# Gram setup amid the sort, both layer norms applied on ScalarE as scale and bias, and TensorE's step in another order

**Profiler page.** One profiled execution on the slowest core, in us unless ns is written; L12 is line 12 of the kernel. 1 busy time (PEld: TensorE's weight loads), 2 busy tenths in 40 slices (PEclk: granted clock), 3 DMA queues, 4 the chain that ended last, 5 costly groups with the idle time before them and its releaser, 6 DMA issues. The chain is left out here.

```text
span 1115.6 us, 15948 instructions
## 1 busy us (share of the span) xinstructions
PE 765.8 (69%) x4636; PEld 628.1 (56%) x4636; DVE 897.1 (80%) x3029; ACT 419.0 (38%) x1036; POOL 580.8 (52%) x529
## 2 busy tenths in 40 slices
PE   0002688888989977996999999999997212434323
PEld 0002467777777766875888888888885202121123
DVE  7994999996888886999699970388887788989388
ACT  1004677773333333553555555200000312425223
POOL 2000000004777764047777777788888878787400
PEclk9999988898999996997999999855555565665656
DMA  7000101112222212111222220000000111435401
GB/s 247 0 0 14 43 26 41 38 45 53 54 51 56 56 8 12 58 62 48 79 73 70 81 84 9 9 7 7 7 7 8 9 46 38 121 91 152 110 19 38
DMA packets 72794, 55.14 MB, mean 49 GB/s; under 512 B 32534, under 2 KB 65433, under 8 KB 72732
## 3 DMA queue, kind: packets, MB, share of 16 engines
q1 hardware_dynamic: 56204, 48.72, 13.8%
q0 software_dynamic: 16384, 5.54, 6.1%
q10 hardware_dynamic: 144, 0.20, 0.0%
HBM read 36.65 MB, written 17.76 MB: 49 GB/s over the span
## 5 line engine op out<-in xcount | busy, mean ns | idle before, releaser
L563 POOL DMA_INDIRECT sb_arena<-table,sb_arena x384 | 445.9, 1161 | 168.5 <-issue 116.7
L547 POOL DMA_INDIRECT sb_late<-lists,sb_window_at x128 | 127.9, 999 | 298.2 <-DMA lists<-sb_arena 256.5
L743 PE MATMUL ps_four<-sb_late 128*128 128x64 bf16 x1064 | 138.0, 301 | 3.1 <-DVE sb_late L1396 0.3
L1394 DVE TENSOR_TENSOR sb_late<-sb_far_lo,sb_iota_lo 128x1792 bf16<-128x1792 bf16 x76 | 83.1, 1093 | 69.0 <-PE ps_four L743 66.2
L743 PEld LDWEIGHTS ps_four<-sb_late 128*128 128x128 bf16 x1064 | 122.4, 143 | 18.5 <-DVE sb_late L1396 16.9
L716 PE MATMUL ps_four<-sb_we,sb_arena 128*128 128x128 f32 x1024 | 131.9, 282 | 0.0
L716 PEld LDWEIGHTS ps_four<-sb_we,sb_arena 128*128 128x128 f32 x1024 | 119.7, 192 | 14.7 <-issue 14.7
L708 PE MATMUL ps_H<-sb_x2nT,sb_we 128*128 (+1 forms) x512 | 124.6, 388 | 0.0
L931 ACT ACTIVATE sb_arena<-ps_H,sb_be_c 128x256 f32<-128x256 f32 x256 | 107.2, 471 | 30.5 <-PE ps_H L708 28.6
L708 PEld LDWEIGHTS ps_H<-sb_x2nT,sb_we 128*128 128x128 f32 x512 | 95.1, 196 | 11.0
L859 ACT ACTIVATE sb_arena<-sb_arena,sb_owner_mid 128x368 f32<-128x368 f32 x128 | 76.6, 598 | 52.7 <-DVE sb_arena L1124 49.8
(11 more groups left out here) (279 smaller groups left out, 1406.1 us busy)
## 6 DMA issues: line engine op xcount, KB each, us to landing
outputs<-sb_arena SPq DMA_DIRECT2D x24, 512.0 KB, 2.6
sb_arena<-outputs SPq DMA_DIRECT2D x12, 1024.0 KB, 6.2
sb_arena<-in_adj SPq DMA_DIRECT2D x32, 256.0 KB
sb_arena<-table,sb_arena POOLq DMA_INDIRECT x384, 2.8
sb_x2nT<-in_L_ffn_edge_index SPq DMA_DIRECT2D x8, 512.0 KB, 7.7
sb_xs<-in_x SPq DMA_DIRECT2D x32, 128.0 KB, 2.6
out_x<-sb_xs SPq DMA_DIRECT2D x12, 256.0 KB, 2.6
sb_late<-lists,sb_window_at POOLq DMA_INDIRECT x128
```

The costliest lines, as they stand in the source:

```text
L547: pool.indirect_dma_start(bk.bitcast(i32)[:, p * WINDOW:(p + 1) * WINDOW], None, lists, bass.IndirectOffsetOnAxis(ap=window_at[:, p:p + 1] ...
L563: pool.indirect_dma_start(rows[:, g, c, o, :], None, table[0:M, :], bass.IndirectOffsetOnAxis(ap=idxT[:, at:at + 1], axis=0), bounds_check ...
L743: last = nc.tensor.matmul(ps_F, hot_lo[k][:, :, c], hot_hi[k][:, :, c], start=(first and c == 0), stop=(end and c == FB - 1))
L1394: V.tensor_tensor(hot_lo[k], far_lo[:, bass.ds(b * FB, FB)].unsqueeze(1).to_broadcast([P, P, FB]), iota_lo[:, :, :], ALU.is_equal)
```

**Timings so far.**

| what | value |
|---|---|
| time, median of 3 runs | 1115.24 us (1113.79 to 1115.86) |
| profiled execution, time and span | 1117.35 us, span 1115.6 us |
| busy: PE, DVE, ACT, POOL | 765.8, 897.1, 419.0, 580.8 us |
| mean granted TensorE clock, share of full speed | 0.818 |
| first adjacency copy of the graph loop (L1239) | 114.5 us |
| first window fetch of GpSimd (L547) | 264.37 us, after 256.54 us idle |
| last table copy of the graph loop on VectorE (L1259) | 438.57 us |
| first row gather of GpSimd (L563) | 485.85 us, after 51.88 us idle, released by DVE L1366 |
| VectorE splits the expert bias (L1171 to L1175 on 512 columns) | 106.23 to 110.44 us |

**Task.**

```python
x = x + gnn(_layernorm(x), adj, epsilon, W1, b1, rms_weight, W2, b2)
x = x + ffn(_layernorm(x), W_gat, att_src, att_dst, ..., edge_index)

# gnn
agg = epsilon * x + einsum('bnm,bmd->bnd', adjacency, x)
h = einsum('bnd,dh->bnh', agg, W1) + b1                  # 512 wide
h = silu(rmsnorm(h) * rms_weight)
out = einsum('bnh,hd->bnd', h, W2) + b2

# ffn: per node a table row (a_src, a_dst, h of x @ W_gat); per edge a softmax weight over
# the edges of its destination; the sums by destination give the gates of the experts
h = (x_flat @ W_gat).reshape(M, HEADS, NUM_EXPERTS)
e = leaky_relu(a_src[src] + a_dst[dst]); alpha = softmax of e over the edges with equal dst
agg = segment_sum(h[src] * alpha[:, :, None], dst) + b_gat
scores = layernorm(agg) ... mean over heads; top 2 of 4; w = softmax
out = sum over experts of g * (gelu(x @ W1[e] + b1[e]) @ W2[e] + b2[e])
```

**Modification.** Four things are done. The Gram matrix's copy is moved into the middle of the sort, with ScalarE's `w1T` ahead of its first counts, and the split of the expert bias moves from the setup to step 35. VectorE no longer applies the two layer norms: it computes `centre`, minus mean times root, and ScalarE writes `xn` and `x2n` as scale and bias. The copy of the table rows goes to ScalarE, and the mean and variance of both norms lie in one tile. TensorE's step, which ran ... Y, O, R, X, Q, runs Y, R, Q, O, X, and VectorE adds O to the residual after `uu` instead of before it.

```diff
@@ TensorE, step @@
                 if on(i, 1):
                     ...
                     nc.tensor.matmul(ps_Y, gram[:, :], aggT[:, q, :], start=True, stop=True).then_inc(s["y_in_psum"], 1)
+                if on(i, 2):
+                    pe.wait_ge(s["root_ready"], i + 2)
+                    some(pe, s["x2nT_ready"], i - 4)
+                    some(pe, s["rb_ready"], i - 2)
+                    for u in range(2):
+                        last = nc.tensor.matmul(ps_R[:, u * P:(u + 1) * P], root[:, 4 + u:5 + u].to_broadcast([P, P]),
+                                                ident[:, :], start=True, stop=True)
+                    last.then_inc(s["rb_in_psum"], 1)
+                if on(i, 1):
+                    pe.wait_ge(s["form_ready"], i)
+                    ...
+                    for u in range(2):
+                        last = nc.tensor.matmul(ps_Q[:, u:u + 1], form[:, q, u * P:(u + 1) * P], ones[:, 0:1], start=True, stop=True)
+                    last.then_inc(s["ss_in_psum"], 1)
                 if on(i, 3):
+                    if i == COUNT_STEPS:
+                        pe.wait_ge(s["windows_ready"], 1)
                     pe.wait_ge(s["s_ready"], i - 2)
                     ...
                     last.then_inc(s["o_in_psum"], 1)
-                if on(i, 2):
                     ...
-                    last.then_inc(s["rb_in_psum"], 1)
                 if on(i, 4):
                     pe.wait_ge(s["x2n_ready"], i - 3)
                     ...
                     last.then_inc(s["x2nT_in_psum"], 1)
-                if on(i, 1):
                     ...
-                    last.then_inc(s["ss_in_psum"], 1)
@@ ScalarE @@
+            act.wait_ge(s["w1T_in_psum"], 1)
+            nc.scalar.activation(w1T, bank_T[:, :].rearrange("p (c d) -> p c d", c=HC), ACT.Identity).then_inc(s["w1T_ready"], 1)
             act.wait_ge(s["owners_ready"], 1)
             ...
             count_above(0, COUNTED_BEFORE)
             ...
             def step(i, p):
+                if on(i, 5):
+                    act.wait_ge(s["tb_in_psum"], i - 4)
+                    some(act, tb_stored[q], 16 * half(i - 5, q), None)
+                    nc.scalar.activation(tb[:, q, :, :].rearrange("p u c -> p (u c)"), ps_B, ACT.Identity).then_inc(s["tb_ready"], 1)
                 if on(i, 0):
                     ...
                     nc.scalar.activation(aggT[:, p, :], ps_A, ACT.Identity).then_inc(s["aggT_ready"], 1)
                 some_counts(0)
+                if on(i, 4):
+                    act.wait_ge(s["centre_ready"], i + 2)
+                    some(act, s["x2nT_in_psum"], i - 5)
+                    for u in range(2):
+                        last = nc.scalar.activation(x2n[:, p, u, :], xs[:, 2 * (i - 4) + u, :], ACT.Identity,
+                                                    bias=centre[:, 1, u:u + 1], scale=root[:, 2 + u:3 + u])
+                    last.then_inc(s["x2n_ready"], 1)
                 if on(i, 2):
                     act.wait_ge(s["rb_in_psum"], i - 1)
                     some(act, s["x2nT_in_psum"], i - 3)
                     some(act, s["u_ready"], i - 2)
                     nc.scalar.activation(rb[:, :], ps_R, ACT.Identity).then_inc(s["rb_ready"], 1)
+                if on(i, -1):
+                    act.wait_ge(s["centre_ready"], i + 2)
+                    some(act, s["aggT_in_psum"], i)
+                    for u in range(2):
+                        last = nc.scalar.activation(xn[:, q, u, :], xs[:, 2 * (i + 1) + u, :], ACT.Identity,
+                                                    bias=centre[:, 0, u:u + 1], scale=root[:, u:u + 1])
+                    last.then_inc(s["xn_ready"], 1)
                 some_counts(1)
                 ...
-            act.wait_ge(s["w1T_in_psum"], 1)
-            nc.scalar.activation(w1T, bank_T[:, :].rearrange("p (c d) -> p c d", c=HC), ACT.Identity).then_inc(s["w1T_ready"], 1)
             piped(step)
@@ VectorE, before the loop @@
-            take_keys(0, REAL1)
+            take_keys(0, REAL1, range(0, ECOLS // SEG // 2))
+            dve.wait_ge(s["weights"], 16 * 16)
+            dve.wait_ge(s["pool_const"], 2)
+            dve.wait_ge(s["gram_in_psum"], 1)
+            V.tensor_copy(gram[:, :], bank_A[:, 0:D])
+            V.tensor_scalar(cross[:, 0:1], bank_A[:, D:D + 1], 2.0, None, ALU.mult)
+            V.tensor_scalar(cross[:, 1:2], bank_A[:, D + 1:D + 2], H * RMS_EPS, None, ALU.add).then_inc(s["gram_ready"], 1)
+            take_keys(0, REAL1, range(ECOLS // SEG // 2, ECOLS // SEG))
             ...
-            dve.wait_ge(s["gram_in_psum"], 1)
-            V.tensor_copy(gram[:, :], bank_A[:, 0:D])
             ...
             stack(b2_r, b2_parts).then_inc(s["b2_ready"], 1)
-            stack(be2_r, be2_parts).then_inc(s["be2_ready"], 1)
@@ VectorE, step @@
                 if on(i, -1):
-                    if peeled:
-                        dve.wait_ge(s["ln1_mv"], i + 2)
-                    last = V.tensor_scalar(var[:, 0:2], mv[:, q, :, 1], LN_EPS, None, ALU.add)
                     ...
+                    dve.wait_ge(s["ln1_mv"], i + 2)
                 if on(i, 4):
                     dve.wait_ge(s["ln2_mv"], i - 3)
-                    last = V.tensor_scalar(var[:, 4:6], mv2[:, p, :, 1], LN_EPS, None, ALU.add)
                     ...
+                if on(i, -1) or on(i, 4):
+                    last = V.tensor_scalar(var[:, 0:4].rearrange("p (k u) -> p k u", k=2), mvs[:, q, :, :, 1], LN_EPS, None, ALU.add)
+                if on(i, 2):
+                    dve.wait_ge(s["ss_in_psum"], i - 1)
+                    last = V.tensor_scalar(var[:, 4:6], ps_Q, cross[:, 1:2], H * RMS_EPS, ALU.add, ALU.max)
                     ...
                     rsqrt("newton", var[:, :], root[:, :], nhalf[:, :], newt[:, :], i + 1, fillers).then_inc(s["root_ready"], 1)
                     dve.wait_ge(s["root_ready"], i + 2)
+                    V.scalar_tensor_tensor(centre[:, :, :], mvs[:, q, :, :, 0], -1.0, root[:, 0:4].rearrange("p (k u) -> p k u", k=2),
+                                           ALU.mult, ALU.mult).then_inc(s["centre_ready"], 1)
                     ...
-                    for u in range(2):
-                        last = V.tensor_scalar(x2n[:, p, u, :], tiles(i - 4)[u], mv2[:, p, u, 0:1], root[:, 4 + u:5 + u], ALU.subtract, ALU.mult)
-                    last.then_inc(s["x2n_ready"], 1)
                     ...
-                    for u in range(2):
-                        last = V.tensor_scalar(xn[:, q, u, :], tiles(i + 1)[u], mv[:, q, u, 0:1], root[:, u:u + 1], ALU.subtract, ALU.mult)
-                    last.then_inc(s["xn_ready"], 1)
                     ...
-                if on(i, 3):
-                    xg = xs[:, bass.ds(2 * (i - 3), 2), :]
-                    dve.wait_ge(s["o_in_psum"], i - 2)
-                    V.tensor_tensor(xg, xg, ps_O, ALU.add).then_inc(s["x1_ready"], 1)
                 if on(i, 2):
                     dve.wait_ge(s["rb_ready"], i - 1)
                     ...
                     last.then_inc(s["u_ready"], 1)
                 if on(i, 3):
+                    xg = xs[:, bass.ds(2 * (i - 3), 2), :]
+                    dve.wait_ge(s["o_in_psum"], i - 2)
+                    V.tensor_tensor(xg, xg, ps_O, ALU.add).then_inc(s["x1_ready"], 1)
                     alone(dve)
                     dve.wait_ge(s["x1_ready"], i - 2)
-                    mean_var("ln2", i - 2, tiles(i - 3), st2, mv2[:, q, :, :])
+                    mean_var("ln2", i - 2, tiles(i - 3), st2, mvs[:, p, 1, :, :])
+                if i == BIAS_STEP:
+                    stack(be2_r, be2_parts).then_inc(s["be2_ready"], 1)
```

More of the change, by code:

```diff
@@ L232, in build @@
         st = sb("st", [P, 2, 6])
-        mv = sb("mv", [P, 2, 2, 2])
+        mvs = sb("mvs", [P, 2, 2, 2, 2])
+        centre = sb("centre", [P, 2, 2])
         var = sb("var", [P, 6])
@@ L238, in build @@
         st2 = sb("st2", [P, 2, 6])
-        mv2 = sb("mv2", [P, 2, 2, 2])
         idx = sb("idx", [P, 2], i32)
@@ L327, in build @@
                  "setup_chain", "be2_ready", "b2_ready", "idx_out", "edge_chain", "gate_chain", "comb_chain", "ln1_stats", "ln1_mv", "ln2_stats",
-                 "ln2_mv", "ms_ready", "newton", "root_ready", "rb_in_psum", "rb_ready", "gate_newton", "agg_in",
+                 "ln2_mv", "ms_ready", "newton", "root_ready", "centre_ready", "rb_in_psum", "rb_ready", "gate_newton", "agg_in",
                  "gates_e", "gates_exp", "gates_ready", "hh_in_psum", "hh_ready", "eo_in_psum", "eo_used",
@@ L353, in build @@
         COUNT_PIECES = 4
+        BIAS_STEP = GRAPHS + 3
         SORT_OPS = 2 * SENT // 8
@@ L611, in step @@
                     last.then_inc(s["adjT_in_psum"], 1)
-                if isinstance(i, int) and i == COUNT_STEPS + 1:
-                    pe.wait_ge(s["windows_ready"], 1)
                 if on(i, 5):
@@ L628, in step @@
                     last.then_inc(s["h_in_psum"], 1)
```

(86 more changed lines are left out.)

**Outcome.** Change in run time: +6.2%.

The changed kernel takes 1185.28 us (median; 1181.7 to 1187.51) beside 1115.55 us of the kernel before in the same runs: 1.0625 times, 95% interval 1.0594 to 1.0656. It is slower by 70 us; 1150 was predicted, with 1174 as the upper end. The profiled execution of the changed kernel spans 1182.3 us, 66.7 more than before.

What follows compares the result with a forecast made beforehand. The prediction took the loop over 32 graphs to bound the kernel, its end moving with the loop's end. Steps +54 us and setup -19 us gave about +35 us: 1150 us, 1122 to 1174 in 8 of 10.

Steps and rivals of the forecast that it cites:

- the loop's delay to reach the end one for one: Loop over 32 graphs, ahead of the row gathers: the kernel's end was taken to move with the loop's end.
- rb waits for X, and not for R: Loop step: X stays behind O and ScalarE's rb waits for X, so VectorE's L1315 starts some 1.4 us later.
- the way to a faster kernel: Rival, loop step: R releases rb ahead of O, step about 0.5 us shorter, kernel about 1081 us; faster given 0.13.
- taking four operations off VectorE gains nothing: Loop step: the layer norms' four VectorE operations (1.2 us) sat in the shadow of the rb wait; removal gains nothing.
- +1.8 us a step, some 30 steps: +54 us: Graph loop: O behind R and Q, and the later residual addition, lengthen each step; sorting steps a little less or more.
- the clock: Graph loop: more TensorE idle could lower its granted clock and stretch R, Q, O and X; upper side open, no size.
- The gain of the setup: Setup: 15.37 us of VectorE waiting for the Gram matrix and 4.2 us of expert-bias splitting taken off, -19 us.

**Why the prediction was right in its way and wrong in its size.**

The main cause of the 70 us: in TensorE's queue, which runs in program order, the product O was put behind R (the RMS factor) and Q (the sum of squares), and so behind the step's Newton result, while X, the transposes of the second layer norm's rows, stayed behind O, and ScalarE's copy rb still waits for X. O's 2.05 us then lie in the round from one Newton end to the next: VectorE's wait for rb grew from 0.6 to 3.6 us in a plain step. With X alone moved ahead of O, and all else of the change kept, the kernel took 1131.5 us, 14 over the kernel before instead of 70.

Point by point:

- The prediction took the loop's delay to reach the end one for one, and that held: loop end, first row gather and end of the kernel came 66.6, 67.6 and 66.7 us later.
- That rb waits for X, and not for R, held: in a plain step R ended at 369.19 us, X at 372.10, and rb started at 372.19. With it held the rejection of the way to a faster kernel (rb released ahead of O, a step 0.5 us shorter, 1081 us). And where rb did come ahead of O, with X moved, the plain step was 8.44 us, as before the change, and not shorter. R's and X's results share a PSUM bank, and the kernel guards the read by a semaphore. The Trainium skill, "PSUM — Partial Sum Buffer", section "PSUM bank collisions raise a hardware error", asks for such guards by bank and quadrant, or simply by bank, and not by address; no run here shows the kernel without the guard.
- That taking four operations off VectorE gains nothing in the step held: its busy time between 120 and 260 us fell from 127 to 93 us while the steps became longer. With TensorE's order and the place of the residual addition put back, and the norms left on ScalarE, the plain steps took 8.43 us, as before the change.
- The step that failed is the size of one term, "+1.8 us a step, some 30 steps: +54 us", with "a little less or more" in the steps that also sort. It measured 2.66 us over 31 steps, 82.4 us. Two things were in it. First, the new order costs more than was summed, above all in the sorting steps. With TensorE's waits filled by redundant work, so that the granted clock was 1.00, the loop was still 65.9 us longer than before, 2.1 a step: 1.9 to 2.0 in a plain step, close to the sum, but 2.1 to 2.8 in a sorting one (12.8 us against 10.0 to 10.7). Second, the clock, which the prediction named only as a reason for the upper end of the range and put at nothing in the sum. TensorE waits longer in each step, and the granted clock between 120 and 260 us fell from 0.88 to 0.76. H, the hidden layer's product, took 3.76 us instead of 1.97, and A, the product with the adjacency, 1.91 instead of 1.03; both stand ahead of Y, the Gram product on which VectorE's `form` waits. The kernel before had a slow H in most sorting steps too, but there `form` waited for nothing; now it waited 0.83 us for Y in a sorting step, and 0.8 to 1.2 in the plain steps that took 11.62 us instead of 10.4. Filling the waits took the kernel from 1185.3 to 1170.3 us, and the excess over the kernel before from 69.7 to 53.5 us: 16 us. As the kernel before ran at 0.88 itself and was not measured with its waits filled, the line between the two parts is only near.
- The gain of the setup, predicted at 19 us, was 20 at the first operation of the loop and 16 at its first uu: ScalarE's first sixteen counts now stand ahead of the first normalised rows, and VectorE waited 3.7 us for them.
- The sum as measured: 66 for the change at full clock, 16 for the lower clock, 16 off for the setup, 66 us; the profiled spans differ by 66.7, the medians by 69.7.

The two halves of the new order hang together. With TensorE's order put back alone the kernel took 1153.2 us, because the residual addition stayed behind uu: B, the product for the table row, waits for that addition, as its result shares a bank with O, and TensorE's row from B to X closed another round, 9.2 us at full clock and 10.9 to 12.5 below it. With the addition put back as well the kernel took 1113.3 us. And with X ahead of O, the new order kept, and the waits of the sorting steps filled, it took 1114.4 us: the loss against the kernel before is explained by the place of X and by the clock.

What these two kernels do not show is the gain of the setup. They end 3.5 and 2.4 us ahead of the kernel before, though their first uu starts 16 us earlier; from there to the last residual addition both take 11 us longer than before. With TensorE's order and the addition put back, that lies in the sorting steps: VectorE waited 15.6 us for O between 120 and 260 us, against 3.5 before. In its steps of 10.69 us O itself waited 0.91 us for ScalarE's copy of the table row, which the change had moved there; in its longer steps O stood behind H and A below full clock. With X ahead of O, 5.8 of the 11 us lie ahead of the last uu, nearly all in the sorting steps, and 5.5 behind it: there X waits 3.9 us for x2n, O stands behind X, and the last addition waits 5.7 us for O, against 1.8 before. The 4.2 us split of the expert bias, moved to VectorE's last steps, is not among them: behind it VectorE waited 1.31 us more for the store of the last table row. How much of the 11 us would come back with the table copy on VectorE, or with the old order in the last steps alone, stays open.

**What to carry to other kernels.**

An engine that works in program order turns the place of an instruction into a dependency: before moving a product behind one that waits for this step's result, follow what waits behind it, and price the whole round from result to result, not the moved instruction. A guard that waits for the last writer of a shared bank pulls that writer's queue position into the round; moving the small writer ahead of the long product was worth 55 us here. And when a change makes TensorE wait, put the lower clock level into the sum from rows that show it, for the operations that would then be on the path.

**What the runs showed of the hardware.**

Between 120 and 260 us the granted clock was 0.76 in the changed kernel, where TensorE was busy for 108 of 140 us and waited 2.7 us ahead of B in its sorting steps; it was 1.00 in the same kernel with the waits filled (busy 124.5 of 140, no wait above 1.1 us). The busy time alone does not tell the clock: in the same stretch it was 0.87 at 107 us with order and addition put back, and 0.91 at 106 us with the order put back alone, and between 300 and 400 us the changed kernel had 0.96 at 77 of 100 us. The Trainium skill, "TensorE: Matmul & The Clock Gate", section "What's actually happening", has two levels, 1.2 and 2.4 GHz, of which activity sets the upper one; the rows agree, with H at 3.76 and at 1.97 us, close to two to one.

Which operations were slow in a sorting step went with the wait ahead of them: after the 2.7 us for x2nT it was B, H and A; with that wait filled, and 2.3 us spent waiting for the Newton result instead, it was O, X and the transposes, and the kernel was no faster (1186.8 us). Redundant products in one gap were no gain here while the next gap was left open.
